# A fused transformer layer: attention's output goes through DRAM and stays with columns on partitions, instead of being turned on TensorE

**Trace summary.** The page is one execution under the profiler, slowest core; times in us unless marked ns, Lnnn a source line. Parts: engine busy times, 40 slices in busy tenths (PEclk is TensorE's granted clock), DMA queues, the critical chain, the costliest instruction groups (busy, mean ns, idle before and its releaser), DMA issues.

```text
span 838.4 us, 16979 instructions
## 1 busy us (share of the span) xinstructions
PE 789.4 (94%) x4706; PEld 385.3 (46%) x4738; DVE 584.9 (70%) x1198; ACT 424.3 (51%) x650; POOL 233.1 (28%) x432
## 2 busy tenths in 40 slices
PE   6999989999999999999999999988999889999990
PEld 2545634344344434444443444433887444444440
DVE  3659868888888888888888888840578562112666
ACT  0322246665676667567666657765554323233231
POOL 3334221222123122212312221221165500006363
PEclk9999969999999999999999999997999899999996
DMA  9755221220331133022202302001689674548987
GB/s 330 250 126 125 94 65 28 56 56 2 54 54 36 19 54 54 5 50 54 47 8 54 54 16 39 1 27 32 195 301 368 237 273 131 146 128 234 283 229 205
DMA packets 54455, 94.76 MB, mean 113 GB/s; under 512 B 9168, under 2 KB 21968, under 8 KB 54416
## 3 DMA queue, kind: packets, MB, share of 16 engines
q1 hardware_dynamic: 42720, 67.28, 30.2%
q0 software_dynamic: 6080, 16.78, 7.2%
q10 hardware_dynamic: 5616, 10.23, 3.2%
HBM read 59.00 MB, written 32.77 MB: 109 GB/s over the span
## 4 chain that ended last, share of the span: by engine, by line
PE 79%; DVE 9%; issue 4%; DMA 3%; DVEq 2%; ACT 1%; SPq 0%; POOL 0%; POOLq 0%; ACTq 0%
PE ot L1412 17%; PE sm L1373 16%; PE st L1396 16%; PE st L1521 11%; PE st L1327 5%; PE st L1476 4%; PE sm L1371 3%; PE sm L1384 2%; DVEq L1248 2%; PE ot L1327 1%; DVE stat L1067 1%; DVE early L1278 1%; DMA x_res<-x 1%; DVE early L1251 1%; DVE pmax L1010 1%
## 5 line engine op out<-in xcount | busy, mean ns | idle before, releaser
L1010 DVE TENSOR_REDUCE pmax<-sm 128x1 f32<-128x512 f32 (+3 forms) x432 | 268.5, 666 | 55.8 <-PE sm L1373 55.4
L842 ACT ACTIVATE arena<-st 128x1024 f32<-128x1024 f32 (+2 forms) x288 | 240.1, 881 | 90.4 <-PE st L1396 85.3
L1373 PE MATMUL sm<-k_ring,arena 96*128 96x512 bf16 (+3 forms) x768 | 207.7, 330 | 2.0 <-issue 0.3
L1396 PE MATMUL st<-arena,k_ring 99*128 99x512 bf16 (+3 forms) x768 | 186.1, 331 | 3.7 <-ACT arena L842 3.4
L1521 PE MATMUL st<-arena,early 128*128 x312 | 143.8, 604 | 5.3 <-ACT early L902 4.5
L1412 PE MATMUL ot<-arena,v_ring 128*32 128x512 f32 (+2 forms) x1152 | 128.5, 538 | 1.7 <-ACT o_sb L834 1.7
L708 POOL TENSOR_SCALAR_AFFINE_SELECT arena<-arena 128x512 f32<-128x512 f32 x96 | 60.5, 638 | 235.1 <-ACT arena L842 235.0
L1008 DVE TENSOR_REDUCE nmax<-sm 128x1 f32<-128x384 f32 (+3 forms) x176 | 101.7, 635 | 8.1 <-PE sm L1373 5.2
L1373 PEld LDWEIGHTS sm<-k_ring,arena 96*128 96x128 bf16 x768 | 72.9, 98 | 74.8 <-DVE pmax L1010 29.9
L1396 PEld LDWEIGHTS st<-arena,k_ring 99*128 99x128 bf16 x768 | 64.3, 98 | 70.3 <-issue 26.9
L842 ACT ACTIVATE early<-st 128x256 f32<-128x256 f32 (+1 forms) x96 | 55.8, 605 | 71.9 <-PE st L1396 71.9
(11 more groups left out here) (182 smaller groups left out, 699.1 us busy)
## 6 DMA issues: line engine op xcount, KB each, us to landing
attn<-routed SPq DMA_DIRECT2D x39, 256.0 KB, 3.2
experts_out<-early ACTq DMA_DIRECT2D x39, 256.0 KB, 3.4
arena<-we SPq DMA_DIRECT2D x8, 1024.0 KB, 8.0
arena<-q_parts SPq DMA_DIRECT2D x16, 384.0 KB, 4.4
attn<-xT SPq DMA_DIRECT2D x4, 1024.0 KB, 9.4
arena<-q_parts SPq DMA_DIRECT2D x16, 256.0 KB, 4.3
x_res<-x SPq DMA_DIRECT2D x16, 256.0 KB, 4.5
q_parts<-early SPq DMA_DIRECT2D x24, 128.0 KB, 2.2
```

Of the source, the lines that this page charges most:

```text
L842: nc.scalar.activation(probs_at[s % NPROB][:, 2 * hp:2 * hp + 2, 0:w], st[:, 2 * hp:2 * hp + 2, 0:w], ACT.Exp, scale=SCALE).then_inc(exp_d ...
L1010: return nc.vector.tensor_reduce(dst, src, AX.X, ALU.max)
L1373: ins = nc.tensor.matmul(sm[:, par, col:col + w], q_ring[0:ROWS, r, q_col(h, qt * P):q_col(h, qt * P) + P], k_ring[0:ROWS, r, k0:k0 + w], ...
L1396: ins = nc.tensor.matmul(st[:, h, 0:CH - c0], k_ring[0:MROW + 3, r, kb * P:(kb + 1) * P], q_ring[0:MROW + 3, r, q_col(h, half * CH) + c0:q ...
```

**Starting point.**

- median of three runs: 841.54 us (838.53 to 842.97)
- the profiled execution's own time: 840.17 us
- its span: 838.4 us
- busy over the span: PE 789.4, DVE 584.9, ACT 424.3, POOL 233.1 us

**Reference program.**

```python
q = rope(split_heads(x @ Wq, 32)); k = rope(split_heads(x @ Wk, 8)); v = split_heads(x @ Wv, 8)
scores = einsum('bkgqd,bkmd->bkgqm', q, k) / sqrt(16)        # causal mask
attn = softmax(where(causal, scores, -inf))
out = einsum('bkgqm,bkmd->bkgqd', attn, v)
x = layernorm(x + out.reshape(b, s, 512) @ Wo)
logits = x @ W_gate + b_gate
y = relu(einsum('bsd,edh->bseh', x, W_e) + b_e)              # only the two best experts are kept
x = layernorm(x + mean(y of the two best experts))
```

**Patch.** The list of bank uses loses the two that turned the output (37 are left), and VectorE's small inversion and multiplication go with them. ScalarE still copies `ot` to `o_sb`; a DMA then stores it to DRAM, and from the third unit on 16 DMAs of 32 KB per unit load one job: 128 columns by 512 tokens of sums into `attn`, and the denominators, 16 times repeated, into `den`. VectorE inverts all 128 by 512 elements of `den` in one instruction, and GpSimd multiplies 128 by 512 elements. There are 16 jobs; those of units 2 to 14 come at the end of a unit, behind its last bank use, one in the last unit and two in the projection. The projection reads `attn` as it lies: gathering, turning and copying go. The first three units are taken out of the loops of VectorE, GpSimd and SyncE. A square root in the expert stage moves by one tile.

```diff
-              "A..B.W.", "AB....W.", "A.B..WW", "A...B", "A..B.", "AWW.B"]
-
-PLACES = {4: ("mt", 1), 27: ("mt", 0), 37: ("ot", 1), 38: ("ot", 0)}
+              "A..B.W.", "AB....W.", "A.B..WW", "A..B", "A.B.", "AWW.B"]
+
+PLACES = {4: ("mt", 1), 27: ("mt", 0)}
...
-SEQ_LAST = [("mt", 1), ("ot", 1), ("ot", 0)]
-PLAN_LAST = body_plan(["A.BW", "A.BW", "ABW", "ABW", "ABW", "ABW", "ABW."] + ["ABW"] * 5, SEQ_LAST, False)
+SEQ_LAST = [("mt", 1)]
+PLAN_LAST = body_plan(["A.BW"] + ["ABW"] * 11, SEQ_LAST, False)
...
+JOBS = UNITS
+
+
+NEEDS = {0: QT, QT: JOBS - 1, QT + 4: JOBS}
...
+            def store_out_rows(n, half):
+
+                sp.wait_ge(o_kept, n * 2 + half + 1 + 2)
+                sp.sem_inc(alone, 1)
+                at = sp.value_load(store_at[0:1, bass.ds(n, 1)], min_val=0, max_val=2 * UNITS - 3)
+                sp.dma_start(o_parts[bass.ds(at + 2 * half, 1)].rearrange("u g c t -> (u g c) t"), o_sb[:, half]
+                             ).then_inc(o_stored[half], 16)
+
+            def load_job(n, i, room=0):
+
+                for half in range(2):
+                    sp.wait_ge(o_stored[half], min(n, UNITS) * 16 + 16 if isinstance(n, int) else n * 16 + 16)
+                if room == 0:
+                    sp.wait_ge(job_done, n - 1)
+                sp.sem_inc(alone, 1)
+                at = sp.value_load(job_at[0:1, bass.ds(i, 1)], min_val=0, max_val=(UNITS - 1) * CH)
+                for j in range(2):
+                    rows = o_parts[bass.ds(i * 2 + j, 1)]
+                    for g in range(G):
+                        p = (j * G + g) * DH
+                        src = rows[:, g].rearrange("u c t -> (u c) t")
+                        sp.dma_start(attn[p:p + DH, bass.ds(at, CH)], src[0:DH]).then_inc(job_loaded, 16)
+                        sp.dma_start(den[p:p + DH, room], src[DH:2 * DH]).then_inc(job_loaded, 16)
+
...
+            def unit(n, r, load, after, job):
                 base = NPRO + n * NUSE
+                if after:
+                    store_out_rows(n - 1, 1)
                 max_rows(n, r, 1, base + MT_AT[1])
                 if load:
                     sp.wait_ge(pv_done, n * NSTEP + NPROB)
                     load_unit(n + 2, (r + 2) % RING)
+                if job:
+                    load_job(n, n - 2)
+                store_out_rows(n, 0)
                 max_rows(n + 1, (r + 1) % RING, 0, base + MT_AT[0])
 
-            with sp.Fori(0, 4) as i:
...
+            def job(i, room=0):
+
+                at = pool.value_load(job_at[0:1, bass.ds(i, 1)], min_val=0, max_val=(UNITS - 1) * CH)
+                pool.wait_ge(den_turned, i + 1)
+                settle()
+                rows = attn[:, bass.ds(at, CH)]
+                pool.tensor_tensor(rows, rows, den[:, room], ALU.mult).then_inc(job_done, 1)
+
+            pool.sem_inc(job_done, 1)
+            for n in range(RING):
+                unit(n, PLAN, True)
+                if n > 1:
+                    job(n - 2)
+            with pool.Fori(1, (UNITS - 1) // RING) as i:
                 for k in range(RING):
                     unit(i * RING + k, PLAN, True)
+                    job(i * RING + k - 2)
             unit(UNITS - 1, PLAN_LAST, False)
+            job(UNITS - 3)
...
+                if t in (1, 2):
+                    job(UNITS - 3 + t, t - 1)
...
                     if s == 6:
                         act.wait_ge(pv_done, n * NSTEP + 4 + NPROB)
-                        act.wait_ge(sm_ready, NPRO + n * NUSE - NUSE + OT_AT[0] + 1)
+                        act.wait_ge(o_stored[0], n * 16 + 16)
                         keep_out(0, n)
                 if ahead:
                     weights(n + 1, 0)
                     weights(n + 1, 1)
-                else:
-
-                    act.wait_ge(sm_free, NPRO + n * NUSE)
...
-            with dve.Fori(0, (UNITS - 1) // RING) as i:
+            def job(i, room=0):
+
+                dve.wait_ge(job_loaded, i * (4 * G * 16) + 4 * G * 16)
+                nc.vector.reciprocal(den[:, room], den[:, room]).then_inc(den_turned, 1)
+
+            for n in range(RING):
+                use_banks(n, SEQ, NPRO + n * NUSE, NPRO + n * NUSE)
+                if n > 1:
+                    job(n - 2)
+            with dve.Fori(1, (UNITS - 1) // RING) as i:
                 for k in range(RING):
                     n = i * RING + k
-                    use_banks(n, SEQ, NPRO + n * NUSE, NPRO, n * 2)
-            base = NPRO + (UNITS - 1) * NUSE
-            use_banks(UNITS - 1, SEQ_LAST, base, NPRO, (UNITS - 1) * 2)
-            use_banks(UNITS - 1, [("ot", 1)], base + len(SEQ_LAST), NPRO + len(SEQ_LAST), UNITS * 2, back=False)
-            dve.wait_ge(sm_free, NPRO + (UNITS - 1) * NUSE + len(SEQ_LAST) + 1)
-            dve.sem_inc(attn_done, 1)
-
+                    use_banks(n, SEQ, NPRO + n * NUSE, NPRO + k * NUSE)
+                    job(n - 2)
...
-                    else:
-                        half = use[1]
-                        slot = (n + 1 - (half if back else 0)) * CH + half * 256
-                        o_t = sm[:, par].rearrange("p (q c) -> p q c", c=VW)
-                        nc.vector.reciprocal(rden[:, half, :], o_t[:, :, DH]).then_inc(dve_own, 1)
-                        outs += 1
-                        dve.wait_ge(dve_own, own0 + outs)
-                        nc.vector.tensor_tensor(attn[:, bass.ds(slot, 256)].rearrange("p (q c) -> p q c", c=DH),
-                                                o_t[:, :, 0:DH], rden[:, half, :].unsqueeze(2).to_broadcast([P, 16, DH]),
-                                                ALU.mult).then_inc(sm_free, 1)
-
...
+                if t in (1, 2):
+                    job(UNITS - 3 + t, t - 1)
...
-                else:
-                    half = use[1]
-
-                    pe.wait_ge(o_kept, 2 + n * 2 + (1 - half if back else 2))
-                    for q in range(4):
-                        ins = nc.tensor.transpose(sm[:, par, q * P:(q + 1) * P], o_sb[:, half, q * P:(q + 1) * P], ident[:, :])
...
 
             def project(t, par):
-                pe.wait_ge(trA_kept, t + 1)
+                if t in NEEDS:
+                    pe.wait_ge(job_done, NEEDS[t] + 1)
                 pe.wait_ge(z_done, t + 1)
+                c, q = t // 4, t % 4 * P
                 for k in range(KC):
                     for a in range(2):
-                        ins = nc.tensor.matmul(st[:, 2 - 2 * par + a, 0:WH], a_T[:, par, k], wo_sb[:, k, a],
+                        ins = nc.tensor.matmul(st[:, 2 - 2 * par + a, 0:WH], attn[:, (c * KC + k) * CH + q:(c * KC + k) * CH + q + P], wo_sb[:, k, a],
                                                start=k == 0, stop=k == KC - 1)
                 ins.then_inc(y_ready, 1)
 
...
-                if t + 2 < NT:
-                    turn_attn(t + 2, par)
...
```

More of the change, by code:

```diff
@@ L144 @@
 PLAN = body_plan(PLAN_STEPS, SEQ, True)
-SEQ_LAST = [("mt", 1), ("ot", 1), ("ot", 0)]
-PLAN_LAST = body_plan(["A.BW", "A.BW", "ABW", "ABW", "ABW", "ABW", "ABW."] + ["ABW"] * 5, SEQ_LAST, False)
+SEQ_LAST = [("mt", 1)]
+PLAN_LAST = body_plan(["A.BW"] + ["ABW"] * 11, SEQ_LAST, False)
 PRO = bank_uses(MX, {len(MAXUSES[0]) + 3: ("mt", 0)})
 NUSE, NPRO = len(SEQ), len(PRO)
-assert NUSE % SMB == 0
-OT_AT = [SEQ.index(("ot", half)) for half in range(2)]
+JOBS = UNITS
+NEEDS = {0: QT, QT: JOBS - 1, QT + 4: JOBS}
 MT_AT = [SEQ.index(("mt", half)) for half in range(2)]
 MX_END = [SEQ.index(("mx", half, len(MAXUSES[half]) - 1)) for half in range(2)]
-LAST_OT = SEQ_LAST.index(("ot", 1))
 LAST_MT = SEQ_LAST.index(("mt", 1))
@@ L229, in got_use, with first_bank @@
     return t + k - 1 if t < TWICE else 2 * t - TWICE + k
-def bank(k):
-    return (NPRO + k) % SMB
+def first_bank(r):
+    return (NPRO + r * NUSE) % SMB
 def layer(nc, xT, x, wq, wk, wv, wo, woT, wg, bg, we, be, cos, sin, kcos, ksin, out):
@@ L251, in layer @@
         routed = nc.dram_tensor("routed", [E * REG, D], F32, kind="Internal").ap()
+        o_parts = nc.dram_tensor("o_parts", [2 * UNITS, G, 32, CH], F32, kind="Internal").ap()
         experts_out = nc.dram_tensor("experts_out", [TILES * P, D], F32, kind="Internal").ap()
-        attn = sb("attn", [P, (UNITS + 1) * CH + P * 4], F32)
+        attn = sb("attn", [P, UNITS * CH + 1024], F32)
         x_ch = attn[:, 0:NCHUNK * KC * CH].rearrange("p (b k t) -> p b k t", b=NCHUNK, k=KC)
@@ L285, in layer @@
         o_sb = sb("o_sb", [P, 2, CH], F32)
-        rden = sb("rden", [P, 2, 16], F32)
+        den = sb("den", [P, 2, CH], F32)
+        job_at = sb("job_at", [1, JOBS], I32)
+        store_at = sb("store_at", [1, UNITS], I32)
         pmax = sb("pmax", [P, 16, 2], F32)
@@ L304, in layer @@
         a_tok = sb("a_tok", [P, 2, D], F32)
-        a_T = sb("a_T", [P, 2, KC, P], F32)
         x_res = sb("x_res", [P, 2, D], F32)
@@ L357, in layer @@
         sm = ctx.enter_context(nc.psum_tensor("sm", [P, SMB, CH], F32))
-        turn_bank = [st[:, 0], ot[:, :]]
         turned_bank = [ot[:, :], st[:, 1]]
```

(107 more changed lines are left out.)

**Forecast.** TensorE was taken to set attention's pace (busy 39.8 of every 40 us), VectorE following with 33 to 35 us. 841.5 + 38 + 2 - 15 - 2 - 4 = 860 us, stated as 858, range 843 to 872.

**Outcome.** Change in run time: +8.2%.

The changed kernel took 910.38 us (908.93 to 911.76, four runs) against 842.25 us, a ratio of 1.0817 with a 95% interval of 1.0782 to 1.0853. The profiled execution has a span of 910.0 us against 838.4. One correction to the text above: the lists of bank uses hold 42 uses before and 40 after, not 39 and 37; two fewer either way.

What follows compares the result with a forecast made beforehand.

Steps and rivals of the forecast that it cites:

- the removed turns: In attention on TensorE's path: removing the output's turning matmuls, 1.8% of the chain, was to save 15 us.
- The inversion's time: On VectorE at the unit's end: inverting 512 elements a row, at about 6.3 ns each, was to take about 3.35 us.
- The wait in a unit: In units 2 to 13: TensorE was to wait 3.2 us for a bank behind VectorE's inversion, 12 times, 38 us.
- The end of attention and the projection: Last unit about 2 us less, projection 4 us less, its two jobs some 2 us more.
- the extra DMAs find idle engines: The added DMAs, like GpSimd's multiplication, were to run on idle engines; the sum has no term for them.
- as the forecast had half feared: In the projection: DMA is 0.99 busy from 630 to 650 us and its work stays, so 4 us counted, not 8.

**Why the prediction had the side right and the size wrong.**

The main cause of the slowdown is that VectorE inverts 128 by 512 denominators in one instruction of 3.35 us at the end of each unit, while TensorE has three banks to write into: TensorE waits about 3 us in each of 12 units, and in ten of them runs part of the unit behind the wait at the lower clock. Inverting one column in place of 512 took the kernel from 910.4 to 858.7 us (one run). With each job's 16 loads of 32 KB merged into two of 256 KB the kernel took 900.2 us; cutting the inversion there into four pieces between the reductions, with more work in all, took it to 846.2 us.

The forecast of 858 us was 52 us too low. Three of its terms failed: it had none for the clock behind the waits (18 us measured), it took the projection stage as shortened where the last two jobs' loads lengthened it, and it counted 15 us for the removed turns, which gave 6.6.

- **The inversion's time: right.** The forecast was 3.35 us. It took 3.351 us; a piece of 128 took 0.942 us, which gives (3351 - 942) / 384 = 6.3 ns an element. The Trainium skill, "VectorE: DVE Perf Modes", section "First, the fixed hardware budget", describes the reciprocal as an iterated divide in hardware with a repeat count of 8. The trace is in keeping with repeated work on each element: the inversion took 4.9 times as long as a reduction of 512 elements (0.69 us).
- **The wait in a unit: right, and what follows it missed.** The forecast was that TensorE waits 3.2 us for a bank in each of 12 units, 38 us. The trace has twelve such waits of 2.96 us. Two of the twelve units took 31.9 us, against 28.7 for the units that no inversion precedes, which is 3.2. But ten of the twelve took 33.1 to 34.3 us: all twelve took 401.0 us, and 12 x 31.9 is 382.8, so 18 us came on top. They are the clock's: the two units had a granted clock of 1.00, five of the ten had 0.95 and five 0.90, and with the same 218 or 219 matmuls in each TensorE was busy for 28.6, 29.9 and 31.0 us; before, the clock was 1.00. With the wait filled by repeated matmuls, nine units took 31.9 us at a clock of 1.00. The prediction had no term for the clock. The filling as a whole gained nothing (908.8 us), since three units at the turns of TensorE's loop grew by 15.6 us, for a cause that is open. The Trainium skill, "TensorE: Matmul & The Clock Gate", section "HAM oscillation — how this bites in real kernels", tells of a kernel whose wait in every turn of its loop sends TensorE back to the slower clock each time; the trace agrees for ten units of twelve, with waits of 2.96 us, and not for the two that stayed at 31.9.
- **What the missing turns give: 6.6 us, not 15.** The step took their 1.8% of the chain as gain. A unit that no inversion precedes takes 28.68 us against 29.15 for the mean unit before, so 0.47 us and 6.6 in 14 units (against the same two units before it is 0.44). The turns took 0.44 us for each half, as TensorE's timeline before shows (a half from 142.16 and one from 143.14 us):
```profile
142.16 0.60 PE L1384 MATMUL sm<-ident,o_sb 128*128 128x128 f32 x4
142.60 0.71 PE L1396 MATMUL st<-arena,k_ring 99*128 99x128 bf16 x4
143.14 0.60 PE L1384 MATMUL sm<-ident,o_sb 128*128 128x128 f32 x4
143.58 0.22 PE L1371 MATMUL sm<-mask,identb 128*128 128x128 bf16 x1
```
  After, TensorE goes from pair to pair of scores at this place without them, and then waits:
```profile
146.92 0.50 PE L1418 MATMUL st<-arena,k_ring 99*128 99x384 bf16 x2 [0.21 <-ACT arena L901]
```
  TensorE comes to the next scores earlier and waits 0.21 us there for ScalarE's exponentials. Over the whole span there are 19 such waits with 7.2 us, against 3 with 3.4 us before. So of the 0.88 us removed from a unit 0.47 are gained and about 0.2 became this wait; where the other 0.2 went is open.
- **The end of attention and the projection: forecast -4 us, measured +18.7 from the weighing in the last looped unit to the first expert tile.** The forecast had 2 us less for the last unit, 4 less for the projection and 2 more for its two jobs. The last unit did better, 3.4 us less up to the projection's first matmul; the projection stage took 22.1 us more. The step that failed is that "the extra DMAs find idle engines". The DMA engines were idle (0.24 busy from 633 to 653 us), but SyncE issues one load in 0.5 us, and the last two jobs' 32 loads, behind a store of attention's last output, kept expert weights and residual rows back. The first expert weights were issued at the projection's first matmul before (583.26 us), and 20.5 us behind it after (653.54 us); measured from that weighing they moved by 17.3 us, nearly all of the 18.7. With two loads per job in place of 16 the kernel took 900.2 us and this stretch was 10.6 us shorter; with the weights ahead of the last loads it took 896.1 us and the stretch was 12.0 us shorter. The turning time taken out of the projection brought nothing that can be seen: from the first weights to the first expert tile it took 74.2 us before and 75.6 after. The DMA engines are 0.94 to 0.99 busy in its last 35 us, so its DMA work is the likely limit, as the forecast had half feared; no run tests it.

The sum: 841.5 + 38 (waits) + 18 (clock) - 6.6 (turns) + 18.7 (projection) + 2.8 (the start, which varied by 4 us between variants) is 912 us, against 910.4. The range of 843 to 872 us left no room for the clock and for the queue of loads, which were not in it.

With two loads per job and the inversion either cut in four or left to one column the kernel took 846 to 847 us, still 0.6% to 0.8% above before: 14 units were 3.3 to 4.3 us shorter, and the stretch from there to the experts 8 us longer. How much of these 8 us a better order of the loads would give back was not tried.

**What to carry to other kernels.**

An instruction that is new on an engine which frees buffers is costed by its length against the buffers that are ahead, not by that engine's busy share: 3.35 us in one piece cost 4.7 us a unit, 3.77 us in four pieces placed in its idle gaps nearly nothing. When a forecast puts a regular wait into TensorE's stream, add a term for the clock behind it, here about half of the wait again (18 us on 38). Count the DMA issues that a change puts ahead of a load on the same queue as time on the path, even where the DMA engines are idle, and take the removal of work as gain only up to the next wait.

**What the runs showed of the hardware that was not expected.**

- Waits of 2.96 us, once in about 33 us, went with a lower granted clock in ten units of twelve and not in two, in one and the same trace: 0.95 over five units, 0.90 over five, 1.00 over two. The same matmuls kept TensorE busy for 28.6 us in a unit at 1.00 and for 31.0 us at 0.90.
- The 32 loads of 32 KB of the last two jobs took SyncE 16.2 us to issue, 0.5 us each; a load of 256 KB in their place took 0.6 to 0.7 us. Eight times the bytes cost hardly more of the queue.
- A TensorE loop with 24 more matmuls in each of its three units waited 2.7 to 4.3 us at three of its turns, with no releaser named. In this run alone one of the queues that carry instructions (q8) was in use all through attention, with 34 transfers from 210 to 610 us, three around each of these waits; in the changed kernel it had none there. This points to code being loaded again, and no run tests it.
